# Residual added by accumulating transfers instead of by GpSimd, and one product order of the first stage exchanged

**Trace summary.** One profiled execution on the slowest core, in us unless ns is written; L12 is line 12 of the kernel. 1 busy time (PEld: TensorE's weight loads), 2 busy tenths in 40 slices (PEclk: granted clock), 3 DMA queues, 4 the chain that ended last, 5 costly groups with the idle time before them and its releaser, 6 DMA issues. The chain is left out here.

```text
span 2010.8 us, 42110 instructions
## 1 busy us (share of the span) xinstructions
PE 1871.5 (93%) x11851; PEld 1117.8 (56%) x11851; DVE 1465.0 (73%) x3476; ACT 1050.6 (52%) x2538; POOL 676.0 (34%) x728
## 2 busy tenths in 40 slices
PE   6888999999999999999999999999899999999975
PEld 4543434444443443444434347777788888778864
DVE  7888888888888888888888854444368855433358
ACT  2325667677676666766666644443333322344444
POOL 4542441111112232232322214776603432233334
PEclk9977999999999999999999999999999999999997
DMA  4443342211223121121212103443312112244362
GB/s 124 140 144 101 99 131 55 69 51 44 69 54 86 42 62 49 50 61 40 64 42 59 40 12 97 125 124 121 117 42 100 69 53 67 90 129 129 98 235 106
DMA packets 196456, 170.43 MB, mean 85 GB/s; under 512 B 92120, under 2 KB 176392, under 8 KB 195976
## 3 DMA queue, kind: packets, MB, share of 16 engines
q1 hardware_dynamic: 177304, 119.95, 21.1%
q0 software_dynamic: 15888, 46.16, 6.5%
q10 hardware_dynamic: 3168, 3.15, 0.5%
HBM read 104.16 MB, written 72.70 MB: 88 GB/s over the span
## 5 line engine op out<-in xcount | busy, mean ns | idle before, releaser
L1786 DVE TENSOR_REDUCE mx<-ps 128x1 f32<-128x512 f32 (+3 forms) x1536 | 762.3, 549 | 104.1 <-PE ps L907 81.1
L1376 ACT ACTIVATE fbuf<-ps 128x512 f32<-128x512 f32 (+3 forms) x1024 | 459.2, 508 | 247.8 <-PE ps L918 234.2
L903 PE MATMUL ps<-rbuf 72*128 72x512 bf16 (+3 forms) x1536 | 503.5, 335 | 31.0 <-DVE mx L1786 20.2
L918 PE MATMUL ps<-rbuf 75*128 75x512 bf16 (+3 forms) x1536 | 499.3, 332 | 19.0 <-DMA rbuf<-mrows 17.2
L918 PEld LDWEIGHTS ps<-rbuf 75*128 75x128 bf16 x1536 | 149.9, 98 | 324.3 <-ACT fbuf L1376 143.4
L1376 ACT ACTIVATE gbuf<-ps 128x512 f32<-128x512 f32 (+2 forms) x512 | 210.2, 470 | 105.4 <-PE ps L918 85.9
L752 POOL TENSOR_SCALAR_AFFINE_SELECT gbuf<-gbuf 128x512 f32<-128x512 f32 x96 | 61.5, 641 | 530.1 <-ACT gbuf L1376 530.1
L903 PEld LDWEIGHTS ps<-rbuf 72*128 72x128 bf16 x1536 | 151.4, 99 | 146.8 <-DVE mx L1786 101.8
L933 PE MATMUL ps<-fbuf 128*32 128x512 f32 (+3 forms) x2048 | 229.1, 520 | 3.6 <-ACT fbuf L1365 0.8
L907 PE MATMUL ps<-maskq,identb 128*128 128x128 bf16 x1024 | 229.3, 224 | 0.0
L759 POOL DMA_INDIRECT y_scr<-wstage,bidx x138 | 139.1, 1008 | 245.3 <-ACT wstage L1420 221.5
(11 more groups left out here) (274 smaller groups left out, 2981.7 us busy)
## 6 DMA issues: line engine op xcount, KB each, us to landing
rbuf<-q_scr SPq DMA_DIRECT2D x192, 96.0 KB
xs_scr<-in_pad SPq DMA_DIRECT2D x8, 1360.0 KB, 6.2
gbuf<-xs_scr SPq DMA_DIRECT2D x69, 136.0 KB
gbuf<-xe_scr SPq DMA_DIRECT2D x69, 136.0 KB
rbuf<-k_scr SPq DMA_DIRECT2D x192, 48.0 KB
gbuf<-y_scr SPq DMA_DIRECT2D x8, 1024.0 KB
q_scr<-gbuf SPq DMA_DIRECT2D x48, 128.0 KB
gbuf<-a_scr SPq DMA_DIRECT2D x12, 512.0 KB, 4.8
```

Source lines behind the costliest of these rows:

```text
L903: ins = pe.matmul(o, qst[par][0:PROWS, i // 4, m, P * (i % 4):P * (i % 4 + 1)], kst[par][0:PROWS, m % 2, 512 * piece:512 * piece + width], ...
L918: pe.matmul(o, kst[par][0:SROWS, m % 2, P * j:P * (j + 1)], qst[par][0:SROWS, h, m, t0:C], start=True, stop=True).then_inc(b_scores, 1)
L1376: act.activation(prob(s)[:, t0:C], ps[:, s % SRING, t0:C], ACT.Exp, scale=SCALE).then_inc(b_exp, 1)
L1786: dve.tensor_reduce(mx[:, i // 4, piece, n:n + 1], ps[:, SRING + s % SRING, 0:width], AX, ALU.max, negate=True).then_inc(b_maxed, 1)
```

**Starting point.**

| what | us |
|---|---|
| median of the runs | 2013.88 |
| the profiled execution, its own time | 2012.9 |
| span of that execution | 2010.8 |
| PE busy / DVE busy / ACT busy / POOL busy | 1871.5 / 1465.0 / 1050.6 / 676.0 |
| first `combine` starts (y_scr just landed, DVE had waited 13.21) | 1942.11 |
| last product of `apply_half` starts, lasts | 2002.08, 0.68 |
| last add of `apply_half` starts, lasts | 2002.79, 0.69 |
| transfers in_x to SBUF and SBUF to out_x, each chunk 512 KB: median from issue to landing | 4.1 and 2.8 |

**Computes.**

```python
xn = layernorm(x)
s  = attention(xn) @ Wo               # 16 heads, causal, two maps per head
y  = two_layers_of_routed_experts(xn) # top 2 of 6, two shared, RMS norm after each
x  = x + s * silu(y)                  # the residual is the input x itself
```

**Patch.**

1. Last stage: x no longer goes through SBUF. Eight transfers copy x from DRAM to the output during the second layer's expert turns, and `finish`, still on POOL, issues a transfer that adds the product to the output (`accum_op=ALU.add`) in place of a `tensor_tensor`. The adds in `apply_half` go, and the product tile `gT` has four buffers in place of two.
2. First stage: PE turns chunk c+1 between the Q/K products and the V/router products of chunk c, in place of after them; ACT copies the turned chunk before `high_part` of tile 1 and before the copy of V.

```diff
-        gT = gbuf[:, 0:2048].rearrange("p (a n) -> p a n", a=2)
+        gT = gbuf[:, 0:4096].rearrange("p (a n) -> p a n", a=4)
...
-            def load_x(c):
-                sp.dma_start(xres[c], xr[c]).then_inc(d_xearly if c < XEARLY else d_xlate, 16)
+            def copy_x(c):
+                sp.dma_start(ov[c], xr[c]).then_inc(d_xcopied, 16)
...
                 if odd == 0 and 0 <= i < NCH:
                     load_attn(i)
-                elif odd == 0 and NCH <= i < NCH + XEARLY:
-                    load_x(i - NCH)
...
+                elif odd == 2 and 0 <= i < NCH:
+                    copy_x(i)
+
+            sp.wait_ge(d_xcopied, 16 * NCH)
             sent(1)
             for c in range(YSLOTS):
                 load_last_y(c)
-            load_x(6)
-            sp.wait_ge(d_turned, 3)
-            load_x(7)
...
-                    sp.dma_start(ov[c], xw[:, TB * c:TB * (c + 1), 0:E]).then_inc(d_out[c % 2], 16)
...
             def finish(c):
...
-                pool.tensor_tensor(xw[:, TB * c:TB * (c + 1), 0:E], gT[:, c % 2].rearrange("p (k n) -> p k n", k=TB),
-                                   xres[c], ALU.add).then_inc(d_fin, 1)
+                g = gT[:, c % GT].rearrange("p (k n) -> p k n", k=TB)
+                if c < NCH - 1:
+                    pool.wait_ge(d_sg, c + 1)
+                    pool.dma_start(ov[c], g, accum_op=ALU.add).then_inc(d_out[c % GT], 16)
+                else:
+                    for half in range(2):
+                        rows = slice(2 * half, 2 * half + 2)
+                        pool.wait_ge(d_sg, NCH + half)
+                        pool.dma_start(ov[c][:, rows], g[:, rows], accum_op=ALU.add).then_inc(d_out[c % GT], 16)
...
-            project(0, 0, True)
-            turn_x(1, 1)
-            project(1, 1)
-            turn_x(2, 0)
...
+            for c in range(NCH):
+                project(c, c % 2, c == 0)
+                if c + 1 < NCH:
+                    turn_x(c + 1, (c + 1) % 2)
+                project_v(c, c % 2, c == 0)
...
                 high_part(c, h, 0)
-                copy_v(c, h)
-                high_part(c, h, 1)
                 if c + 1 < NCH:
                     copy_turned(c + 1, 1 - h)
+                high_part(c, h, 1)
+                copy_v(c, h)
...
             def apply_half(c, half):
...
-                go(dve.tensor_tensor(g, g, ps[:, 2 * (c % 2) + half], ALU.mult))
-                rows = slice(TB * c + 2 * half, TB * c + 2 * half + 2)
-                dve.tensor_tensor(xw[:, rows, 0:E], g.rearrange("p (k n) -> p k n", k=2), xres[c][:, 2 * half:2 * half + 2],
-                                  ALU.add).then_inc(d_sg, 1)
+                dve.tensor_tensor(g, g, ps[:, 2 * (c % 2) + half], ALU.mult).then_inc(d_sg, 1)
...
             def weigh(c):
...
-                if c < 2:
+                if c < GT:
                     dve.wait_ge(d_turned, c + 1)
                 else:
-                    dve.wait_ge(d_fin, c - 1)
+                    dve.wait_ge(d_out[c % GT], 16 * (c // GT))
```

More of the change, by code:

```diff
@@ L229, in build @@
         aT = xf
-        gT = gbuf[:, 0:2048].rearrange("p (a n) -> p a n", a=2)
+        gT = gbuf[:, 0:4096].rearrange("p (a n) -> p a n", a=4)
         ain = [quarter(buf, i) for buf in (gbuf, rbuf[:, :].bitcast(F32)) for i in range(4)]
-        xres = [quarter(fbuf, 1), quarter(fbuf, 2), quarter(fbuf, 4), quarter(gbuf, 4), quarter(wqk, 0), quarter(fbuf, 3),
-                quarter(wstage[:, :, :].rearrange("p a n -> p (a n)"), 0), quarter(gbuf, 2)]
-        XEARLY = 3
+        GT = 4
         ytile = []
@@ L312, in build @@
         n_stored = [sem(f"n_stored{p}") for p in range(2)]
[L314 to L318, removed]
+        d_out = [sem(f"d_out{i}") for i in range(GT)]
+        d_ain, d_xcopied = sem("d_ain"), sem("d_xcopied")
+        d_yin = m_in + [sem(f"d_yin{s}") for s in range(2, YSLOTS)]
+        d_turned, d_aT, d_proj, d_nw, d_g, d_sg = (
+            sem("d_turned"), sem("d_aT"), sem("d_proj"), sem("d_nw"), sem("d_g"), sem("d_sg"))
         block = ctx.enter_context(nc.Block())
@@ L618, in _ @@
                 load_last_y(c)
-            load_x(6)
-            sp.wait_ge(d_turned, 3)
-            load_x(7)
             for c in range(YSLOTS, NCH):
                 load_last_y(c)
-            for c in range(NCH):
-                if c < NCH - 1:
-                    sp.wait_ge(d_fin, c + 1)
-                    sp.dma_start(ov[c], xw[:, TB * c:TB * (c + 1), 0:E]).then_inc(d_out[c % 2], 16)
[L628 to L634, removed]
+            for i in range(GT):
+                sp.wait_ge(d_out[i], 16 * (NCH // GT + (i == (NCH - 1) % GT)))
         @block.gpsimd
@@ L807, in _ @@
                 send_out(1, q)
+            ov = out.rearrange("b (h k p) e -> (b h) p k e", h=2, p=P)
             def finish(c):
-                pool.wait_ge(d_sg, c + 1)
-                if c < XEARLY:
-                    pool.wait_ge(d_xearly, 16 * XEARLY)
-                else:
-                    pool.wait_ge(d_xlate, 16 * (NCH - XEARLY))
-                pool.tensor_tensor(xw[:, TB * c:TB * (c + 1), 0:E], gT[:, c % 2].rearrange("p (k n) -> p k n", k=TB),
-                                   xres[c], ALU.add).then_inc(d_fin, 1)
+                g = gT[:, c % GT].rearrange("p (k n) -> p k n", k=TB)
+                if c < NCH - 1:
+                    pool.wait_ge(d_sg, c + 1)
+                    pool.dma_start(ov[c], g, accum_op=ALU.add).then_inc(d_out[c % GT], 16)
+                else:
+                    for half in range(2):
+                        rows = slice(2 * half, 2 * half + 2)
+                        pool.wait_ge(d_sg, NCH + half)
+                        pool.dma_start(ov[c][:, rows], g[:, rows], accum_op=ALU.add).then_inc(d_out[c % GT], 16)
+            pool.wait_ge(d_xcopied, 16 * NCH)
             for c in range(NCH):
@@ L821, in _ @@
                     finish(c - 1)
+            finish(NCH - 1)
         @block.tensor
@@ L851, in project, with project_v @@
                 last.then_inc(a_proj_k, 1)
+            def project_v(c, h, first=False):
                 if not first:
@@ L1504, in gate_silu @@
                 for k in range(TB):
-                    g = gT[:, c % 2, E * k:E * (k + 1)]
+                    g = gT[:, c % GT, E * k:E * (k + 1)]
                     act.activation(g, g, ACT.Silu, scale=rsx[:, c % 2, k:k + 1]).then_inc(d_g, 1)
@@ L2010, in combine @@
                 else:
-                    dve.wait_ge(d_yin[c % YSLOTS], 32 * (c // YSLOTS + 1))
+                    first = 16 * NCH // 2 if c % YSLOTS < 2 else 0
+                    dve.wait_ge(d_yin[c % YSLOTS], first + 32 * (c // YSLOTS + 1))
                 dve.wait_ge(s_added, 2 * (n + 1))
@@ L2069, in apply_half @@
             def apply_half(c, half):
-                dve.wait_ge(d_xlate, 16 * (NCH - XEARLY))
                 dve.wait_ge(d_g, TB * c + 2 * half + 2)
-                g = gT[:, c % 2, 2 * E * half:2 * E * (half + 1)]
-                go(dve.tensor_tensor(g, g, ps[:, 2 * (c % 2) + half], ALU.mult))
-                rows = slice(TB * c + 2 * half, TB * c + 2 * half + 2)
-                dve.tensor_tensor(xw[:, rows, 0:E], g.rearrange("p (k n) -> p k n", k=2), xres[c][:, 2 * half:2 * half + 2],
-                                  ALU.add).then_inc(d_sg, 1)
+                g = gT[:, c % GT, 2 * E * half:2 * E * (half + 1)]
+                dve.tensor_tensor(g, g, ps[:, 2 * (c % 2) + half], ALU.mult).then_inc(d_sg, 1)
             def weigh(c):
                 dve.wait_ge(m_y, TB * (NCH + c + 1))
-                if c < 2:
+                if c < GT:
                     dve.wait_ge(d_turned, c + 1)
                 else:
-                    dve.wait_ge(d_fin, c - 1)
-                dve.tensor_tensor(gT[:, c % 2].rearrange("p (k n) -> p k n", k=TB), xw[:, TB * c:TB * (c + 1), 0:E],
+                    dve.wait_ge(d_out[c % GT], 16 * (c // GT))
+                dve.tensor_tensor(gT[:, c % GT].rearrange("p (k n) -> p k n", k=TB), xw[:, TB * c:TB * (c + 1), 0:E],
                                   nwb[:, 1].unsqueeze(1).broadcast_to((P, TB, E)), ALU.mult).then_inc(d_nw, 1)
@@ L2094, in apply @@
                 dve.wait_ge(d_g, TB * (c + 1))
-                par = c % 2
-                s = ps[:, 2 * par:2 * par + 2, :].rearrange("p a n -> p (a n)")
-                dve.tensor_tensor(gT[:, par], gT[:, par], s, ALU.mult).then_inc(d_sg, 1)
+                s = ps[:, 2 * (c % 2):2 * (c % 2) + 2, :].rearrange("p a n -> p (a n)")
+                dve.tensor_tensor(gT[:, c % GT], gT[:, c % GT], s, ALU.mult).then_inc(d_sg, 1)
             for c in range(NCH):
```

**Forecast.** DVE was taken to pace the last stage, with PE then close to the limit, and DVE to limit the nearly full first stage. 2013.9 - 11 (last stage) - 8 (first stage) = 1995 us, range 1988 to 2004 us 8 times in 10.

**Outcome.** The kernel now needs 0.68% less time.

The changed kernel took 2001.86 us (median of 16 runs, 1996.8 to 2011.6), the kernel before, run beside it, 2015.06 us (16 runs, 2010.67 to 2026.59): a ratio of 0.9932, 95% interval 0.9916 to 0.9948, some 13 to 14 us less. The profiled execution took 2002.56 us, its span is 2000.2 us. Single executions of one kernel differ by up to 16 us, so each ratio is taken over all runs and given with its 95% interval; those of the experiments are to 24 runs of the kernel before, with a median of 2016.75 us.

What follows compares the result with a forecast made beforehand.

Steps and rivals of the forecast that it cites:

- the add and the `combine` get in each other's way: Last stage: POOL's add of x slows DVE's `combine`, 5.48 against 3.37 us; removing it saves 2.1 us per chunk, 12.6 us.
- the period of a chunk would be 6.0 us: Last stage: PE's products with Wo nearly limit, period 6.0 us after 7.79; 1.8 us for each of six chunks, 11 us.
- the end of the kernel would cancel: Last chunk: two adds leaving DVE (1.8 us) offset the accumulating transfer, which must read and write the output; counted as nothing.
- the first stage would give 8 us: First stage: turning before V and router hides PE's and DVE's waits; near 1.1 us for each of seven chunks, 8 us.
- The forecast of 1.1 us per chunk: First stage: DVE, with barely a gap left, keeps a gain near 1.1 us for each of seven chunks.
- the copies of x in the expert turns cost nothing: Expert turns: 8 added transfers copying x, where PE sets the pace; counted as nothing.
- The rival that was named: Last stage: eight accumulating transfers at 9 us per 512 KB end about 2024 in old timing; kernel about 2018 us.

**Why the prediction was right in direction and range, and 7 us too low.**

The forecast was 1995 us (1988 to 2004), 19 us less than before. The measured median is 2001.86 us, 13.2 us less. The main cause of the gain is the one that was named: POOL's add of x no longer blocks DVE in the last stage. With the last stage's change alone the kernel took 0.9933 of the time before (medians of 2003.84 and 2016.75 us), and with the whole change 0.9932; with a POOL add of the same size put back into the changed kernel, beside the same `combine`, the ratio was 0.9995.

Point by point:

- That the add and the `combine` get in each other's way, and that `combine` would fall from 5.48 to 3.37 us: right, it took 3.38 us. With POOL's add beside it, one DVE instruction per `combine` waited until that add was over (2.58 us in place of 0.48). The Trainium skill's page "SBUF — State Buffer", section "Who interferes with whom", describes this as an exclusive lock, and these 2.58 us agree with it.
- That the period of a chunk would be 6.0 us, held by PE's products, a gain of 11 us: near in size. It was 5.76 us, and the stage up to the last `combine` took 42.3 us in place of 54.2, so 11.9 us. That PE alone holds it is not shown: DVE was still busy for 9.90 of 10 us and PE for 7.67. Two loops are now about equally long, DVE's three instructions (3.38 + 1.22 + 1.22 us, with slight overlap) and product, turn and copy between PE and ACT (3.72 + 0.89 + 1.15 us).
- That the end of the kernel would cancel, two DVE adds (1.8 us) against a slower store: this failed on both sides. From the start of the last `combine` instruction to the end there were 17.5 us in place of 14.5, so 3.0 us were lost. The adds gave nothing back: to the end of DVE's work it was 7.1 us in place of 7.2, as ACT came to the last chunk's squares later, held by the Silu of the chunk before. The accumulating transfers landed after 5.7 to 6.1 us in place of 2.8, and in the last 11 us they kept the DMA engines busy for 0.68 of the time in place of 0.28 at the same 95 GB/s.
- That the first stage would give 8 us, 1.1 us for each of seven chunks, with DVE as the limit: this step failed. Attention started 3.2 us earlier (123.29 against 126.45 us). PE's waits for a turned chunk fell from eight to four, but in total only from 13.2 to 11.7 us, because one of them was now 7.3 us long. ACT stood 8.8 us, and later 4.2 us, for the store of an earlier chunk's K, because the sync queue had waited for a landing and then spent 59.8 to 68.9 us on attention's first loads, and issued stores almost back to back from there. With those loads moved to ACT's queue the wait was gone, attention started at 117.2 us, 9 us earlier than before the change, and the ratio fell to 0.989 (four runs). The forecast of 1.1 us per chunk nearly comes out there: from 53.41 to 104.58 us four chunks took 12.8 us each, against 13.75 us before (58.78 to 113.78 us). The prediction had looked at the busy shares of the compute engines and not at the queue that empties their buffers.
- That the copies of x in the expert turns cost nothing: right. From the first to the last scatter of the second layer's experts (POOL's transfers of the expert rows to DRAM) it was 209.5 us before and 209.6 us after.
- The rival that was named, that accumulating transfers of 9 us each, one after the other, would make the kernel slower (2018 us): real in kind, at 6.1 us for 512 KB, but below the 9 us that it needed. With four buffers no engine waited for one of them before the end.
- Not forecast: the first `combine` starts 7.6 us after the last scatter is issued, in place of 9.4 us. In the kernel before, the sync queue issued a 512 KB load of x at 1931.18 us, beside the last scatters, and the first load of expert rows at 1937.05 us; in the changed kernel there was no such load, and the first expert rows were loaded from 1935.26 us. That the load of x is the cause is argued and not shown. The profiled executions with the old last stage show 9.4 and 10.3 us, the four with the new one 7.5 to 9.0 us.

The parts of the last stage come to 11.9 - 3.0 + 1.8 = 10.7 us, and that is all of the profiled pair's difference (spans of 2010.8 and 2000.2 us): the last scatter was issued at 1932.67 us before and at 1932.72 us after. With the 3.2 us of the first stage they would be 13.9 us, near the 13.2 us of the medians. Whether these 3.2 us reach the end stays open. In the profiled pair the 3.2 us from the first stage were no longer there after four units of attention (the fifth unit's first reduction at 270.25 us against 266.72), while a run with the first stage's order alone kept a lead (265.82 us there, and 3.6 us at the last scatter). The changed kernel spent more of the first 350 us at the lower level of PE's clock in that execution (1.2 GHz), 78.5 us against 68.3, and one execution with the first stage's old order and the new last stage also came to the fifth unit late, at 269.65 us. The new order alone measured 0.9982 with an interval of 0.9964 to 1.0001, so its gain is not clear of nothing.

**What to carry to other kernels.**

Where DVE sets the pace with instructions that read two SBUF operands, look at what GpSimd runs beside them: a 2.5 us add off the critical path cost 2.1 us on it for each chunk, and showed as a longer DVE busy time, not as a wait. Before hiding a wait of 1 us in a stage of rotating buffers, check the queue that stores them as if it were an engine: add up its issue times per chunk, and see whether it ever has a gap, and what it issues or waits for ahead of the stores. And price an accumulating transfer by its landing time, above all the last one.

**What the runs showed of the hardware.**

- The collision of DVE and GpSimd was all or nothing here: one DVE instruction of 0.48 us took 2.58 us, the seven others kept their time; POOL's add took 2.53 us beside `combine` and 2.35 us in the last chunk, where no `combine` ran beside it.
- An accumulating transfer of 512 KB of float32 from SBUF to DRAM took 1.34 us to issue on POOL and 6.1 us (median) to land, against 2.8 us for a plain store from the sync queue. The Trainium skill, page "DMA: Bandwidth & Descriptors", section "SWDGE vs HWDGE vs iDMA", states that accumulation in a transfer can be issued from GpSimd alone; every accumulating transfer here is on POOL's queue. POOL's issue ran beside `combine` without lengthening it (3.38 us).
- Issuing the stores of one chunk in the first stage (six of Q, three of K, one of V) took the sync queue 10.8 to 12.8 us for chunks 3 to 6 of the changed kernel, where it had fallen behind, nearly the 12.7 us that DVE needs for a chunk; so it caught up slowly, and held ACT for 13.0 us in two waits. With attention's first loads on ACT's queue the same ten stores took 7.3 to 9.8 us. One store of Q took 0.58 us to issue there (median) and 1.02 us in the changed kernel; what makes the difference was not tested.
